# Moving the row transposes of the tile after next into the middle of the second layer

## The diff under test

In the turns from 1 on, the transposes for tile i+2 are issued after output tiles 0 and 1 of the second layer of tile i, and ahead of its output tiles 2 and 3. Turn 0 and everything on the other engines stay as they are.

```diff
                 if i > 0:
+                    down(GROUPS + i, GH[at], GL[at], w2, b2, (0, 1))
                     if i + 2 < TILES:
                         rows_T(i + 2)
-                    down(GROUPS + i, GH[at], GL[at], w2, b2, range(TG))
+                    down(GROUPS + i, GH[at], GL[at], w2, b2, (2, 3))
```

## The computation

```python
xm = _ln(x, ln2_g, ln2_b)
logits = xm @ gate_w.T + gate_b
topv, topi = jax.lax.top_k(logits, TOPK)
gates = jax.nn.softmax(topv, axis=-1)
...
for e in range(NEXP):
    he = _gelu(xm @ exp_w1[e] + exp_b1[e])      # 192 -> 768
    oe = he @ exp_w2[e] + exp_b2[e]             # 768 -> 192
    moe_out = moe_out + comb[..., e:e + 1] * oe
return x + moe_out
```

## The kernel as it stood

| what | us |
|---|---|
| median of 3 | 1565.17 (1562.05 to 1566.36) |
| the profiled execution, its own time | 1561.71 |
| its span in the trace | 1560.0 |
| TensorE busy in the span | 1365.7 (88%) |
| VectorE busy | 988.4 (63%) |
| ScalarE busy | 687.9 (44%) |
| GpSimd busy | 426.0 (27%) |

### Profiler output for the unedited kernel

How to read it: one execution, slowest core, us unless ns; L and a number is a source line. 1 busy time by engine, 2 the same in 40 slices (tenths; PEclk the granted TensorE clock), 3 DMA queues, 4 the chain that set the end, 5 groups by cost and what they waited for, 6 DMA issues and landing times.

```text
span 1560.0 us, 30671 instructions
## 1 busy us (share of the span) xinstructions
PE 1365.7 (88%) x10834; PEld 1168.8 (75%) x10834; DVE 988.4 (63%) x2732; ACT 687.9 (44%) x1616; POOL 426.0 (27%) x410
## 2 busy tenths in 40 slices
PE   4599899989898989898988788878889899999996
PEld 3477777777787777776776577777767789989996
DVE  2356755575557555755566656556567788878884
ACT  0255445544555444544455544334243354454451
POOL 1111111111111111111110015655556444444444
PEclk7699999999999999999999898989899999999998
DMA  2261101111111101110120133232436666666652
GB/s 75 74 178 36 53 24 46 36 53 34 36 36 53 49 21 41 47 53 17 51 66 14 57 150 79 66 87 68 120 97 177 154 144 170 166 145 168 166 128 29
DMA packets 98671, 127.27 MB, mean 82 GB/s; under 512 B 8954, under 2 KB 90883, under 8 KB 94636
## 3 DMA queue, kind: packets, MB, share of 16 engines
q1 hardware_dynamic: 79980, 108.86, 23.2%
q0 software_dynamic: 18624, 17.56, 7.7%
HBM read 73.00 MB, written 53.38 MB: 81 GB/s over the span
## 4 chain that ended last, share of the span: by engine, by line
PE 52%; issue 17%; DVE 13%; ACT 10%; another core or an unknown queue 3%; POOL 2%; DMA 0%; DVEq 0%; POOLq 0%; ACTq 0%; SPq 0%
PE PS L1386 44%; PE PS L1389 8%; ACT PX L724 3%; DVE mx L1014 2%; ACT GF L857 2%; ACT PT L702 2%; DVE GL L1150 1%; POOL rs L609 1%; DVE st L941 1%; POOL UB L625 1%; DVE K L1026 1%; DVE XA L952 1%; ACT GH L702 1%; DVE CNT L1048 1%
## 5 line engine op out<-in xcount | busy, mean ns | idle before, releaser
L1386 PE MATMUL PS<-w2r,GH 128*120 (+1 forms) x864 | 269.6, 372 | 34.0 <-DVE GL L1150 33.7
L724 ACT ACTIVATE PX<-PS,nb 128x165 f32<-128x165 f32 x576 | 177.1, 411 | 193.5 <-DVE nb L1015 193.2
L857 ACT ACTIVATE GF<-PS,b1c 128x480 f32<-128x480 f32 x216 | 142.1, 658 | 240.3 <-PE PS L1386 213.7
L1386 PE MATMUL PS<-w2r,GL 128*120 (+1 forms) x864 | 222.7, 258 | 0.0
L689 POOL DMA_INDIRECT out<-YO,ids x100 | 161.8, 1618 | 186.3 <-DVE flag L1333 161.0
L609 POOL TENSOR_TENSOR rs<-ve,minus_half 128x3 f32<-128x3 f32 (+1 forms) x80 | 59.1, 738 | 517.3 <-DVE ve L946 517.3
L1389 PE MATMUL PS<-ident,PX 128*128 128x128 f32 x864 | 151.0, 304 | 53.4 <-DVE PT L1020 27.7
L1386 PE MATMUL PS<-XH,w1r 128*128 128x480 f32 x432 | 175.5, 406 | 22.8 <-ACT GF L857 7.0
L1386 PEld LDWEIGHTS PS<-w2r,GH 128*120 128x120 f32 x864 | 163.8, 190 | 39.4 <-DVE GL L1150 35.1
L1389 PEld LDWEIGHTS PS<-ident,PX 128*128 128x128 f32 x864 | 105.1, 153 | 91.3 <-DVE PT L1020 38.2
L1386 PEld LDWEIGHTS PS<-w2r,GL 128*120 128x120 f32 x864 | 166.2, 192 | 0.0
(11 more groups left out here) (248 smaller groups left out, 2542.6 us busy)
## 6 DMA issues: line engine op xcount, KB each, us to landing
w1r<-expert_w_parts SPq DMA_DIRECT2D x25, 1536.0 KB
expert_rows<-empty SPq DMA_DIRECT2D x45, 369.4 KB, 6.7
RT<-expert_rows SPq DMA_DIRECT2D x25, 369.4 KB
X<-x_scratch SPq DMA_DIRECT2D x11, 360.0 KB, 3.8
HH<-h_scratch SPq DMA_DIRECT2D x11, 360.0 KB
out<-HH SPq DMA_DIRECT2D x11, 360.0 KB, 3.0
XP<-in_patches SPq DMA_DIRECT2D x32, 108.0 KB
H<-in_txt SPq DMA_DIRECT2D x16, 192.0 KB, 4.6
```

The lines of the kernel that those rows point to most:

```text
L724: last = nc.scalar.activation(PX[:, u % 2, c, to:to + S], PS[:, 2 * (u % 2) + r, c * S:(c + 1) * S], ACT.Exp, bias=nb[:, u, 3 * r + c:3 * ...
L857: nc.scalar.activation(GF[:, m % 3, :], PS[:, 2 + m % 2, 0:GT], ACT.Gelu, bias=bias, scale=1.0).then_inc(gelu_ready, 1)
L1386: return nc.tensor.matmul(o, l, r, start=start, stop=stop)
```

## Expected

The prediction took TensorE to bound the expert tiles, with no work removed. About 21 saturated turns each losing 0.8 us gave 17 us on top of 1565 us: 1582 us, between 1573 and 1591.

## Measured

Change in run time: +1.0%.

| what | before | changed |
|---|---|---|
| median of 10 runs, us | 1560.03 (1553.31 to 1566.36) | 1575.2 (1570.68 to 1579.75) |
| ratio, 95% interval | | 1.0102 (1.0076 to 1.0128) |
| span of the profiled execution, us | 1560.0 | 1572.5 |

The kernel became about 1% slower, 15 to 16 us, and the interval of the ratio is clear of 1. The three runs of before in the table ahead of the prediction are the three longest of the ten.

The account below looks back on a forecast made before the run.

Parts of the forecast that it names:

- TensorE sets the time in the expert tiles: Expert tiles, 1240 to 1300 us: TensorE busy all 60.00 us at granted clock 1.00, VectorE a fifth of its time free.
- The forecast's turn of about 14.3 us: Expert tiles: the length the prediction gave to one turn, about 14.3 us.
- The chain would end 0.8 us too late: Transposes start 3.57 us later; VectorE's low parts end at 1394.6, TensorE free at 1393.84, so it waits some 0.8 us.
- 21 turns of 0.8 us, 17 us in all: Of 22 turns with the transposes about 21 are in the saturated stretch, each losing 0.8 us: 17 us.
- VectorE's second pair of output tiles moves back by about 2 us, and its gap takes that up: VectorE, second layer: second pair about 2 us later, absorbed by its gap before the next first hidden tile.
- The ways to another time: Outcomes other than the forecast: a hidden wait leaving 1565 us (same, chance 0.07), or a lower clock costing more.
- a full TensorE hid a wait which the new one would merely replace: Modelled matmul ends may hide a TensorE wait, say for first-layer weights; time stays 1565 us; chance of same 0.07.
- the clock fall after pauses: TensorE in the expert tiles: a lower clock after the new pauses would cost more; no size or separate chance given.

## Looking back

### Why the prediction was right

The main cause of the loss: the moved transposes start a chain through ScalarE and VectorE that must end before the next first layer on TensorE. It now ends after TensorE has come free, and the saturated engine stands still in each turn of the expert tiles, for 0.74 us between two weight loads. A turn grew from 14.59 to 15.41 us.

**TensorE sets the time in the expert tiles.** Right. Its first layer starts 0.83 us later against the end of the second one, and a turn grew by as much (0.81 us); the expert part of the trace grew by 15.9 us while the kernel's ratio of 1.0102 is worth 15.9 us of 1560. The forecast's turn of about 14.3 us was too short: it measured 14.59 us, but nothing in the sum used it. A busy share of 60.00 us in 60 alone doesn't prove that nothing is hidden: with the changed order, but ScalarE signalling also after the first two of its four passes, TensorE also shows 60.00 us, yet a turn takes 14.73 us against 14.59. The Trainium skill, page "Perfetto Trace Analysis", section "Identifying the Most-Contended Engine", warns that the share of matmul busy time is not a good measure of how close a kernel is to the roofline. This pair of turns agrees in so far as the share is the same while the turns differ.

**The chain would end 0.8 us too late.** Right. In the changed kernel ScalarE starts 0.03 us after the last transpose (1394.91 to 1394.94) and needs 2.67 us, VectorE's two passes end 1.36 us later, and the first layer's first weight load follows 0.07 us after them. Before, the same low parts were ready 0.98 us ahead of that load, because they waited only for VectorE's turn. The runs show that it is this chain. With the transposes after the first output tile, still inside the second layer, the low parts are ready 1.00 us ahead, a turn takes 14.60 us, and the time is that of before within 0.5% (0.9951 to 0.9999). With the transposes left where the change puts them but VectorE's first pass overlapped with ScalarE's last two, so that the low parts are ready 0.68 us sooner after the transposes, a turn is back to 14.73 us and the kernel at a ratio of 1.0006 (0.9977 to 1.0036).

**21 turns of 0.8 us, 17 us in all.** The size was right: 21 x 0.81 = 17 us, and the expert part shows 15.9. The difference lies at the start of the expert tiles, where TensorE also waits on other things: from the weight issue at 1176.33 us to the one at 1226.41 it took 50.08 us before, and 48.93 in the changed kernel (1172.94 to 1221.87). Why this stretch is 1.15 us shorter is not shown. The forecast of 1582 us stands 7 us above the measured 1575.2, mostly because it was counted from 1565.17 us, the median of the three runs at hand, where ten gave 1560.03.

**VectorE's second pair of output tiles moves back by about 2 us, and its gap takes that up.** The gap did take it up, with nothing to spare, but the delay was smaller than 2 us. These two lines are the start of that pair in one turn, first of the kernel before and then of the changed one:

```profile
1393.26 0.41 DVE L1330 TENSOR_SCALAR YO<-PS,cs 120x192 f32<-120x192 f32 x1
```

```profile
1399.36 0.41 DVE L1330 TENSOR_SCALAR YO<-PS,cs 120x192 f32<-120x192 f32 x1
```

Against TensorE's last weight load of the second layer it moved back by 1.73 us (from 0.48 us ahead of 1393.74 to 1.25 us behind 1398.11). Only 0.90 us of this counts against the next first layer, which moved back itself (from 0.58 us ahead of its first weight load to 0.32 us behind it). VectorE's idle time ahead of the high-part copies of the hidden tiles was 16.7 us over the some twenty turns from 1240 to 1540 us, and is 0.9 us now, as these lines of the groups view show, the first of the kernel before and the second of the changed one: 0.8 us in each turn, now nearly all used.

```profile
L1156 DVE CAST GH<-GF 128x480 fp32r<-128x480 f32 x122 | 50.7, 416 | 16.7 <-ACT GF L857 15.9
```

```profile
L1156 DVE CAST GH<-GF 128x480 fp32r<-128x480 f32 x115 | 47.4, 412 | 0.9 <-ACT GF L857 0.2
```

**The ways to another time.** That a full TensorE hid a wait which the new one would merely replace did not come about: the gap appears in its records and in the turn. Nor did the clock fall after pauses of 0.74 us; from 1200 to 1560 us the granted clock is 1.00. It did fall after gaps of 2.53 us, with the transposes behind three output tiles, which took 1626.27 us.

### What to carry to other kernels

When work moves within the order of a saturated engine, count the whole chain that hangs on it on the other engines, up to the next instruction of the saturated engine that needs its result. The move is free up to the slack of the whole chain, and each microsecond beyond it is lost in every turn. Here ScalarE was done with the rows 1.87 us before VectorE came to the low parts (1389.68 to 1391.55), and these were ready 0.98 us before TensorE needed them: 2.85 us of slack. One output tile ahead of the transposes takes 1.78 us of it (a quarter of the 7.13 us of the four before), and nothing was lost. Two take 3.57 us, 0.72 too many, and the gap was 0.74; three take 5.35 us, 2.50 too many, and the gap was 2.53. No place of the transposes was shown to be faster than the one before. If such a move is wanted, shorten the chain first: letting the next engine start on the first half of the result gave back 0.68 of the 0.81 us. The profile may call such a wait "issue", as it did here; the instruction of another engine that ends just before the wait does is then the first to suspect, and a run in which that one ends sooner can show it.

### What the runs showed of the hardware

TensorE's clock fell after some pauses of 2.53 us and not after others. After the one that ended at 1250.17, in the kernel with the transposes behind three output tiles, the granted clock stayed at 1.00; after the one that ended at 1286.03, equally long, it was 0.50 from 1286 to 1288 us and 0.66 from 1288 to 1290, and that turn took 18.66 us against 17.2. The slow turns come in pairs, nine of 18. What decides which pause lowers the clock is not shown. The Trainium skill, page "TensorE: Matmul & The Clock Gate", section "What's actually happening", describes a gate that halves the array's clock after idleness and opens it again with activity, with no level between; the 0.50 agrees, and a mean of 0.66 or 0.91 is a stretch that holds both levels.

The eight weight loads of the transposes spanned 0.80 us between output tiles, in the changed kernel and in the three others alike, and 0.94 us in the kernel before, where they followed the first layer.
